# Attention 0 with values in fp32, a router fed by transposing DMAs, and x added to the shared expert's output

**Trace summary.** One profiled execution on the slowest core, in us unless ns is written; L12 is line 12 of the kernel. 1 busy time (PEld: TensorE's weight loads), 2 busy tenths in 40 slices (PEclk: granted clock), 3 DMA queues, 4 the chain that ended last, 5 costly groups with the idle time before them and its releaser, 6 DMA issues. The chain is left out here.

```text
span 1196.6 us, 30461 instructions
## 1 busy us (share of the span) xinstructions
PE 1045.4 (87%) x9431; PEld 876.7 (73%) x9437; DVE 801.0 (67%) x1923; ACT 573.8 (48%) x1328; POOL 447.1 (37%) x554
## 2 busy tenths in 40 slices
PE   5778888589999899999999999996498998995957
PEld 4556666478888788888888888885387888982324
DVE  3699999487676545544454554444689898855958
ACT  1756667257676433333333333331244654545974
POOL 1467777306656200000000000002865687613757
PEclk9899999799999999999999999999599999997979
DMA  4245554538888442222112222203442426100004
GB/s 159 81 143 170 170 169 130 160 104 254 237 250 242 140 90 53 53 53 52 41 46 53 53 53 53 53 26 108 118 132 69 79 81 145 56 1 1 1 1 141
DMA packets 141374, 120.21 MB, mean 100 GB/s; under 512 B 73184, under 2 KB 129760, under 8 KB 141168
## 3 DMA queue, kind: packets, MB, share of 16 engines
q1 hardware_dynamic: 133104, 95.53, 29.2%
q0 software_dynamic: 7472, 22.20, 5.9%
q10 hardware_dynamic: 720, 1.47, 0.3%
HBM read 56.90 MB, written 46.73 MB: 87 GB/s over the span
## 5 line engine op out<-in xcount | busy, mean ns | idle before, releaser
L1860 ACT ACTIVATE e_h<-e_psH,e_b 128x256 f32<-128x256 f32 x440 | 182.9, 471 | 322.8 <-PE e_psH L1817 225.6
L1817 PE MATMUL e_psH<-eT,W_all 128*128 128x256 f16 x2640 | 301.8, 275 | 15.1 <-PEq L527 6.1
L1833 PE MATMUL e_psY<-W_all,e_h 128*128 (+1 forms) x2640 | 297.0, 273 | 0.0
L1817 PEld LDWEIGHTS e_psH<-eT,W_all 128*128 (+1 forms) x2640 | 260.0, 99 | 48.2 <-issue 12.6
L1833 PEld LDWEIGHTS e_psY<-W_all,e_h 128*128 128x128 f16 x2640 | 258.3, 98 | 29.9
L1392 POOL MEMSET a_top<- 128x256 f32 x1 | 0.3, 312 | 425.6 <-POOLq L1617 425.6
L1968 DVE TENSOR_TENSOR e_h<-e_h 128x512 f16<-128x512 f32 x220 | 152.8, 694 | 7.6
L1966 DVE CAST e_h<-e_h 128x512 f16<-128x512 f32 x220 | 95.1, 432 | 75.7 <-ACT e_h L1860 72.6
L1977 DVE SCALAR_TENSOR_TENSOR e_y_out<-e_psY,e_b 128x256 f32<-128x256 f32 x110 | 41.5, 418 | 132.2 <-PE e_psY L1833 130.6
L1423 POOL DMA_INDIRECT a_y_exp<-y_dram,pos x64 | 62.7, 980 | 62.5 <-DVE xall L1535 52.2
L1794 POOL DMA_INDIRECT xs_dram<-e_rows,e_idx x64 | 74.1, 1157 | 26.4 <-issue 17.1
(11 more groups left out here) (225 smaller groups left out, 1786.5 us busy)
## 6 DMA issues: line engine op xcount, KB each, us to landing
stage<-in_w SPq DMA_DIRECT2D x36, 512.0 KB, 4.2
y_dram<-e_y_out SPq DMA_DIRECT2D x55, 256.0 KB, 2.2
xs_dram<-zero SPq DMA_DIRECT2D x32, 312.0 KB
a_x_in<-in_x SPq DMA_DIRECT2D x32, 128.0 KB, 2.0
a_x_res<-in_x SPq DMA_DIRECT2D x32, 128.0 KB, 2.2
x_dram<-a_x_out SPq DMA_DIRECT2D x32, 128.0 KB, 3.1
xs_dram<-a_xs SPq DMA_DIRECT2D x32, 128.0 KB, 1.7
e_rows<-xs_dram POOLq DMA_DIRECT2D x8, 512.0 KB, 5.2
```

What stands on the lines that cost most here:

```text
L1817: last = nc.tensor.matmul(psH[u][:, k * SLOT:(k + 1) * SLOT], flatW[:, bass.ds(e * 4096 + ((m * 2 + wh) * 1024 + f * P), P)], xT[:, four, ...
L1833: last = nc.tensor.matmul(psY[par][:, r * D:(r + 1) * D], h16[:, par, hh, f * SLOT + r * P:f * SLOT + (r + 1) * P], flatW[:, bass.ds(e * 4 ...
L1860: nc.scalar.activation(h32[:, u % 2, k * SLOT:(k + 1) * SLOT], psH[u][:, k * SLOT:(k + 1) * SLOT], ACT.Relu, bias=b1[:, bass.ds(e * FC + 2 ...
```

**Timings so far.**

| what | us |
|---|---|
| median of 3 runs | 1204.68 (1202.07 to 1206.01) |
| the profiled execution | 1198.22, span 1196.6 |
| PE busy | 1045.4 (87%) |
| DVE busy | 801.0 (67%) |
| ACT busy | 573.8 (48%) |
| POOL busy | 447.1 (37%) |
| last router step of attention 0 ends | 224.3 |
| its four transposing DMAs | issued from 224.17, 5.38 in all |
| first matmul of the experts | 230.24 |
| PE waits for the first routed tile's rows (between 395 and 500) | 3.5, once |
| the router's transposes on PE (128x128 f16, x128) | 12.6 |

**Reference program.**

```python
x = x + attn0(layernorm(x), ctx)      # x 4096x256 (4 batches of 1024), 64 keys a batch, 8 heads
def attn0(q_tok, k_tok):              # swishmax over the keys
    logits = k @ q
    xe = logits * exp(logits - max)
    attn = xe / (sum(abs(xe)) + 1)
    return sum over heads of attn @ k_tok @ value_down @ value_up
xf = layernorm(x)
top_vals, top_idx = top_k(xf @ Wg, 2); top_w = softmax(top_vals)       # 8 experts
shared = relu(xf @ Ws1 + bs1) @ Ws2 + bs2
x = x + shared + sum over the 2 chosen e of top_w * (relu(xf @ W1[e] + b1[e]) @ W2[e] + b2[e])
x = x + attn1(layernorm(x), ctx)      # 16 heads, softmax
x = x + quantised_ffn(layernorm(x))
```

**Change tried.** Attention 0 keeps the values and the transposed probabilities in fp32: 4 matmuls of 128x256 for a tile instead of 12 in fp16, one copy of pT on ScalarE and no low half on VectorE. The router's own transposes and their copy are gone. Instead the sync engine transposes each finished pair of tiles from xs by DMA into one of four slots, and the router reads it there, two steps later than before; the last four pairs stay in the slots and are the first four shared tiles of the experts. Attention 0's loop is now written out over all 32 steps (12 before), and the four weight pieces that it loads are spread over steps 9 to 24. In the experts, x is loaded and added with the bias into the shared tiles' output, and attention 1 reads this sum instead of x and the shared output. The scatter works in groups of 2 tiles with 4 buffers, not 4 tiles with 2, and takes its indices without a copy.

```diff
...
                     else:
-                        nc.scalar.activation(U[:, b, 2 * x:2 * x + 2, 0, :], bank[:, :].rearrange("p (k d) -> p k d", d=D),
-                                             ACT.Copy, scale=XS).then_inc(hi_done, 1)
+                        nc.scalar.activation(U[:, b, 2 * x, :], bank[:, 0:D], ACT.Copy).then_inc(hi_done, 1)
...
-                                                       in1=U[:, b, 2 * x:2 * x + 2, 0, :],
-                                                       op0=ALU.mult, op1=ALU.subtract).then_inc(lo_done, 1)
+                        nc.vector.tensor_copy(U[:, b, 2 * x + 1, :], bank[:, D:2 * D]).then_inc(lo_done, 1)
                     if ffn is not None and b == 0:
                         scale_step(n)
...
-        FIRST = 12
+        FIRST = NT if first else 12
         A = 0 if first else 2
+        PIECE_AT = {9: 0, 14: 1, 19: 2, 24: 3}
...
             if first:
-                skewed(sp, NT, FIRST, [(0, load), (5, load_res), (0, load_piece), (0, clear), (7, store_x), (8, store_n)])
+
+                def turn_pair(i, par):
+
+                    if i % 2 == 0:
+                        return
+                    k = i // 2
+                    for h in range(2):
+                        sp.wait_ge(st_s[h], 16 * (k + 1))
+                    if k >= 4:
+                        sp.wait_ge(logit_ready, 2 * (k - 3))
+                    sp.dma_start_transpose(eT[:, k % 4, :].rearrange("p (c t) -> p c t", t=SLOT),
+                                           d["xs"][k * SLOT:(k + 1) * SLOT, :]).then_inc(ld_eT[k % 4], 16)
+                skewed(sp, NT, FIRST, [(0, load), (5, load_res), (0, load_piece), (0, clear), (7, store_x), (9, turn_pair),
+                                       (8, store_n)])
                 for k in range(2):
                     sp.wait_ge(st_x[k], NT * 8)
                     sp.wait_ge(st_s[k], NT * 8)
-                for k in range(AHEAD):
-                    sp.dma_start_transpose(env["eT"][:, k, :].rearrange("p (c t) -> p c t", t=SLOT),
-                                           d["xs"][k * SLOT:(k + 1) * SLOT, :]).then_inc(env["ld_eT"][k], 16)
                 sp.wait_ge(st_zero, NT * 16)
             else:
                 skewed(sp, NT, FIRST, [(0, load)])
...
             def values(i, par):
                 b = batch(i)
-                pe.wait_ge(p_lo, i + 1)
+                pe.wait_ge(p_hi, i + 1)
                 if past(i, ob):
                     pe.wait_ge(out_done, (i - ob) * OUTK + 1)
                 for u in range(NU):
-                    for ph, uh in ((0, 0), (0, 1), (1, 0)):
-                        off = ((b * NU + u) * 2 + uh) * D
-                        last = nc.tensor.matmul(psO[par % ob][:, 0:D], pT[:, par, ph, u * P:(u + 1) * P], U[:, bass.ds(off, D)],
-                                                start=u == 0 and ph == 0 and uh == 0, stop=u == NU - 1 and ph == 1)
+                    last = nc.tensor.matmul(psO[par % ob][:, 0:D], pT[:, par, u * P:(u + 1) * P],
+                                            U[:, bass.ds((b * NU + u) * D, D)], start=u == 0, stop=u == NU - 1)
                 last.then_inc(pv_ready, 1)
 
-            def transpose_n(i, par):
-                pe.wait_ge(n_lo, i + 1)
-                if past(i, 1):
-                    pe.wait_ge(nT_done, i)
-                for k in range(4):
-                    last = nc.tensor.transpose(psX[:, k * P:(k + 1) * P],
-                                               xs[:, par, k // 2, (k % 2) * P:(k % 2 + 1) * P], ident16[:, :])
-                last.then_inc(nT_ready, 1)
-
             def router(i, par):
-                pe.wait_ge(nT_done, i + 1)
+                k, half = i // 2, i % 2
+                pe.wait_ge(ld_eT[k % 4], 16 * (k // 4 + 1))
                 if past(i, 1):
                     pe.wait_ge(logit_done, i)
-                k = 0
+                n = 0
                 for m in range(DC):
                     for xh in range(2):
+                        at = (xh * DC + m) * SLOT + half * P
                         for gh in range(2):
-                            last = nc.tensor.matmul(psL[:, 0:EXPERTS], x2T[:, par, (xh * DC + m) * P:(xh * DC + m + 1) * P],
-                                                    wg16[:, m, gh, :], start=k == 0, stop=k == 7)
-                            k += 1
+                            last = nc.tensor.matmul(psL[:, 0:EXPERTS], eT[:, k % 4, at:at + P], wg16[:, m, gh, :],
+                                                    start=n == 0, stop=n == 7)
+                            n += 1
                 last.then_inc(logit_ready, 1)
 
             stages = [(A + 2, scores), (A + 1, transpose_x), (A + 4, transpose_p), (A + 5, values)]
             if first:
-                stages = [(2, scores), (1, transpose_x), (4, transpose_p), (9, router), (5, values), (8, transpose_n)]
+                stages = [(2, scores), (1, transpose_x), (4, transpose_p), (11, router), (5, values)]
             skewed(pe, NT, FIRST, stages)
 
         @block.scalar
...
-                nc.scalar.activation(pT[:, par, 0, :], psP[:, :], ACT.Copy, scale=PS).then_inc(p_hi, 1)
+                nc.scalar.activation(pT[:, par, :], psP[:, :], ACT.Copy).then_inc(p_hi, 1)
 
...
-            def p_low(i, par):
-                dve.wait_ge(p_hi, i + 1)
-                nc.vector.scalar_tensor_tensor(out=pT[:, par, 1, :], in0=psP[:, :], scalar=PS, in1=pT[:, par, 0, :],
-                                               op0=ALU.mult, op1=ALU.subtract).then_inc(p_lo, 1)
-
...
-                                               op0=ALU.mult, op1=ALU.add).then_inc(out_done, 1)
+                nc.vector.tensor_tensor(x, psO[par % ob][:, 0:D], res, ALU.add).then_inc(out_done, 1)
 
...
 
             if first:
-                stages = [(3, largest), (3, negate), (2, x_low), (5, p_low), (6, output), (0, moments_in),
+                stages = [(3, largest), (3, negate), (2, x_low), (6, output), (0, moments_in),
                           (6, moments_out), (0, mean_in), (3, weighted), (6, mean_out), (0, eps_in), (3, sums),
...
 
             def load(i, par):
                 if i >= 2:
-                    sp.wait_ge(shared_added, i - 1)
-                sp.dma_start(xall[:, i, :], d["x1"][i * P:(i + 1) * P, :]).then_inc(ld_x[par], 16)
-                sp.dma_start(y_sh[:, par, :], d["y"][i * P:(i + 1) * P, :]).then_inc(ld_y[par], 16)
...
-            def add_shared(i, par):
-                pool.wait_ge(ld_x[par], turns(i, par))
-                pool.wait_ge(ld_y[par], turns(i, par))
-                if i >= 2:
-                    pool.wait_ge(weighed, (i - 1) * 2)
-                nc.gpsimd.tensor_tensor(acc[:, par, :], xall[:, i, :], y_sh[:, par, :], ALU.add).then_inc(shared_added, 1)
...
 
             def weigh_first(i, par):
-                dve.wait_ge(shared_added, i + 1)
+                dve.wait_ge(ld_x[par], turns(i, par))
                 dve.wait_ge(ld_e[par], 2 * turns(i, par))
                 nc.vector.scalar_tensor_tensor(out=acc[:, par, :], in0=y_exp[:, par, 0, :], scalar=wts[:, i, 0:1],
-                                               in1=acc[:, par, :], op0=ALU.mult, op1=ALU.add).then_inc(weighed, 1)
+                                               in1=xall[:, i, :], op0=ALU.mult, op1=ALU.add).then_inc(weighed, 1)
...
         b2 = sb("b2", [P, NE * D])
         stage = env["stage"]
-        SG = 4
-        rows = sb("rows", [P, 2 * SG, 2 * D], F16)
+        SG, NB = 2, 4
+        rows = sb("rows", [P, NB * SG, 2 * D], F16)
         xT, ld_x = env["eT"], env["ld_eT"]
+        HELD = SHARED - AHEAD
...
-            peeled(SHARED, SHARED + 2)
-            four_steps(eng, SHARED + 2, NTILE, step)
+            peeled(SHARED, SHARED + 4)
+            four_steps(eng, SHARED + 4, NTILE, step)
...
         @block.sync
         def _(sp):
+            def first_row(i):
+
+                if isinstance(i, int) and i < AHEAD:
+                    return (i + HELD) * SLOT
+                if i < SHARED if isinstance(i, int) else not routed[0]:
+                    return i * SLOT - AHEAD * SLOT
+                return i * SLOT
+
             def load(i, four):
                 if isinstance(i, int) and i < AHEAD:
                     return
                 if past(i, 4):
                     sp.wait_ge(h_ready, (i - 3) * NU)
                 sp.dma_start_transpose(xT[:, four, :].rearrange("p (c t) -> p c t", t=SLOT),
-                                       d["xs"][bass.ds(i * SLOT, SLOT), :]).then_inc(ld_x[four], 16)
+                                       d["xs"][bass.ds(first_row(i), SLOT), :]).then_inc(ld_x[four], 16)
+
+            def load_add(i, four):
+
+                par = four % 2
+                if past(i, 2):
+                    sp.wait_ge(st_y[par], turns(i - 2, par))
+                sp.dma_start(y_out[:, par, :, :], d["x1"][bass.ds(first_row(i), SLOT), :].rearrange("(k p) c -> p k c", p=P)
```

(144 more changed lines are left out.)

20 lines of the change are left out of this document (7 added, 13 removed).

**Forecast.** VectorE was taken to limit attention 0, with TensorE near its limit after the change. Savings of 14 + 2 + 2 + 6 = 24 us gave 1180 us, 8 times in 10 between 1164 and 1194, faster by over 0.3% with 0.93.

**Outcome.** Slower: a run takes 1.0% more time than it did.

The changed kernel is slower: 1218.9 us median of 6 runs (1214.73 to 1219.63), beside 1205.35 us for the kernel before in the same runs. The ratio is 1.0103, interval [1.0074, 1.0131]. The profiled execution took 1214.73 us, with a span of 1212.9 against 1196.6. The traces are 16.3 us apart, the medians 13.6.

What follows compares the result with a forecast made beforehand.

Steps and rivals of the forecast that it cites:

- In the experts TensorE stays the limit and VectorE has room for the added x: Experts: TensorE remains the limiting engine and VectorE can take on adding x; no loss was booked for it.
- The forecast of 2 us less from the finer scatter: Experts: the finer scatter should remove most of the single 3.5 us wait, 2 us less.
- A period of 4.3 to 4.4 us, 14 us less over 32 tiles: Attention 0, steady part: the time per tile falls from some 4.8 us to this, about 14 us less.
- The estimate for TensorE: Attention 0: TensorE gains 0.2 us a tile and needs about 4.15; VectorE alone would allow 4.1.
- the credit: Attention 0: dropping the router's transposes saves TensorE 12.6/32 = 0.39 us a tile.
- 363 VectorE instructions in 100 us: Attention 0 before the change: VectorE's instruction starts, read as about 11.5 a tile, a period of some 4.8 us.
- Between the blocks about 2 us less: Between attention 0 and the experts: of four transposing DMAs (5.38 us) only the last and its router remain.
- In attention 1, 6 us of 13: Attention 1: dropping GpSimd's add frees up to 0.4 us of VectorE a tile; TensorE nearly as busy, so 6 us counted.
- the 486 hoped for: Attention 1: VectorE's first weighted add, 890 ns, should come nearer its twin's 486 ns without the GpSimd add beside it.
- The strongest way to the other side: Attention 0: sync engine's in-loop transposes hold up queued loads and stores, period 5.0 us, about 1210 us; slower given 0.04.

**Why the prediction was wrong.**

**The outcome and its main cause.** The forecast was 1180 us; the kernel took 1218.9, 1.03% above the kernel before. Two new orders of work in the in-order queues cost more than all savings. First, attention 0's four weight pieces were moved from steps 0 to 3 into steps 9, 14, 19 and 24 of the full pipeline: with them back at the first four steps the kernel took 1199.8 us, a ratio of 0.9975. Second, x for shared tile 13 was issued behind the last pair of weight pieces: with this one load moved ahead of them the kernel took 1206.54 us, 1.0031. With both it took 1193.49 us, 0.992 [0.9892, 0.9948]. So 22 us of loss came from two positions, and without them the change is a gain of 0.8%.

**The step that failed: what was left out of the sum.** The prediction went through arithmetic removed, added and moved, and did not price the move of the weight pieces at all. It is in the diff, and the kernel before has the durations: 1050 ns and 1057 ns on ScalarE and 2124 ns on GpSimd for a 128x1024 piece. In the first steps, before the pipeline is full, these removed pieces gave back only 3.9 us. In the full pipeline each turned a step of 4.52 us into one of 8.4 to 9.0. GpSimd was busy 76% of the time there, which seems to leave room; but it first waited 2.57 us for ScalarE's half and then worked 2.13, and this chain stood ahead of its normalisation of the next tiles. Its own work is 3.77 us in a step of 4.52, and 3.77 + 4.70 = 8.47, an estimate that meets the 8.44 measured.

**"In the experts TensorE stays the limit and VectorE has room for the added x": wrong.** VectorE has room in the mean, but its bias add must wait for a load, and the split of the next weight piece stands behind it. At the last shared tile it waited 7.7 us, the weight pieces passed the delay on, and TensorE stopped for 16.0 us ahead of the first routed tile where it had waited 3.5. The forecast of 2 us less from the finer scatter failed with it: the last scatter was issued at 375.0 us, not 397.6, but in the kernel after the scatter did not decide when the first routed tile starts. TensorE started 1.0 us after the last weight piece was split, at 430.2 against 429.2. In the kernel before, where the trace puts the wait of 3.5 us down to the rows' transfer, the same distance was already 1.3 us, 405.1 against 403.8. So earlier rows alone could have won some 0.3 us, an estimate from these two distances, not 2. That stop should have been read from both sides before a gain was booked for it.

**"A period of 4.3 to 4.4 us, 14 us less over 32 tiles": right in direction, mis-sized.** VectorE did hand the limit to TensorE. With the weight pieces out of the way every step took 4.52 us and TensorE was busy for 20.00 of 20 us. The estimate for TensorE was 4.15. The price of the fp32 values was about right, 2.04 us a tile (1.96 with the weight pieces early) against an estimated 2.05. What failed was the credit: 0.39 us for the router's transposes, taken from their summed durations. The busy time of the values' matmuls from 100 to 180 us (with the granted clock, the DMA share and GB/s behind), before and with the weight pieces early:

```profile
100.00:180.00 80.00, 23.52 (x192) 1.00 0.57 170
100.00:180.00 80.00, 34.97 (x143) 1.00 0.81 218
```

In steps of 4.81 and 4.52 this is 1.41 and 1.98 us a tile. TensorE's busy time in the same stretch before was 65.4 of 80 us, or 3.93 in a step; 3.93 + (1.98 - 1.41) = 4.50, and 4.52 was measured, so the credit left no trace in the step. The busy times of TensorE's six groups of matmuls, counted apart, add up to 78.1 us there against the 65.4 of their union, so they do overlap; that this hid the transposes is argued, not isolated. The loop from first to last tile took 140.1 us instead of 149.0: 9 us, not 14. In the changed kernel itself it took 157.4. One reading on the way was off without harm: 363 VectorE instructions in 100 us were called about 11.5 a tile, but at 4.81 us a tile they are 17.5; the period of 4.8 us was right.

The Trainium skill, FP8 and Floating Point Precision, section TensorE Precision Notes, says that a true fp32 product takes four passes through the array. By that rule four fp32 products would be 16 passes against 12 in fp16, a factor of 1.33, which is an estimate from that page. The traces give 1.98/1.41 = 1.40 in the steady stretch and 1.96/1.47 = 1.33 over the whole loop, so they agree with it to 5%.

**"Between the blocks about 2 us less": wrong, and small.** The four transposing DMAs at the end went, but the last pair's transfer and its router now stand there. From the last transposed probabilities to the first expert matmul it took 17.5 us instead of 16.8. In the five variants it took between 15.9 and 19.0, so the 0.7 us is no loss that is shown; the 2 us did not come.

**"In attention 1, 6 us of 13": right there, but paid for elsewhere.** The stretch went from 261.7 to 253.2 us, 8.5 less, and with the early sum undone alone it took 260.0, so that the sum is worth 6.8 there. The first weighted add on VectorE fell from 890 to 633 ns, not to the 486 hoped for; with the sum undone it takes 888. But in the changed kernel the same sum costs 10.2 us in the experts: with it undone the kernel took 1214.36 us, ratio 1.009 [1.0061, 1.012] beside 1.0103 [1.0074, 1.0131]. There it moved time rather than saving it. With the one load of x moved ahead of the weight pieces the experts took 597.6 us, against 599.8 with the sum undone, and the kernel 1.0031 [1.0005, 1.0058] of the time before: so placed, the sum pays.

**The strongest way to the other side had the wrong mechanism.** It was that the sync engine's in-loop transposes would stretch the period to 5.0 us. The mean period in the changed kernel was 157.4/31 = 5.08, but the transposes had no part in it: with all of them in place and the weight pieces early, the steps stayed at 4.52 us, at a DMA share of 0.80 against 0.57 before. Its 1210 us lay nearer to the measured 1218.9 than the forecast did, by luck: the reason was wrong, and it is 9 us short.

**What stays open.** With both orders mended TensorE still stops 8.6 us at the first routed tile, not 3.5, and the shared tiles take 168.6 us, not 160.8. Undoing the early sum alone left 9.0 and 165.0, and the coarse scatter with both orders mended left 8.6 and 167.6. The shared tiles took 164.9 to 168.6 us in all the variants, with loads of x and without, so no run tells what the 4 to 8 us come from. The stop that is left ends, in every variant, 1.0 us after the last weight piece is split; why the pieces are late is not shown. Loads of x, finer scatter and weight pieces share the DMA engines there (share 1.06 at 300 to 350 us against 0.88 before); the two undone together were not run.

**What to carry to other kernels.**

Price every move in a diff, not only what is added or removed: a piece of work that waits on another engine costs its wait and its length on an in-order queue, and in a full pipeline that is a longer step even where its engine is busy only three quarters of the time. When a load is given a new consumer, look at the loop's edges: ask which waits stand ahead of it in the issuing queue at the last iteration, and what stands behind its consumer. A saving on a busy engine counts by the gap that it leaves in the step, not by the sum of the removed durations.

**What the runs showed of the hardware.**

In the kernel after, a 256 KB load of x, issued beside weight pieces of 512 KB each, transposes and the scatter, took 6.7 us from issue to landing in the median and 8.6 at most. The 256 KB stores in the same stretch took 6.5 in the median and 10.0 at most; over the routed tiles (500 to 800 us), with a DMA share of 0.20, the same stores took 2.2. After the stop at the first routed tile the same 48 matmuls of 128x256 in fp16 took 6.74 us where they usually take 5.40. The mean granted clock was 0.50 from 420 to 430 us, where TensorE did nothing (that is 1.2 GHz, half of the full 2.4), 0.85 in the next 10 us and 1.00 after. In the kernel before they took 7.08 us after a wait of only 3.5, with a mean of 0.83 from 400 to 410 us. These two stops cost 1.3 and 1.7 us more than their length, and the short one no less than the long one.
